# Sampled attention sums: products written with the ten sampled rows innermost, two heads per reduction

**Profiler page.** The page is one execution under the profiler, slowest core; times in us unless marked ns, Lnnn a source line. Parts: engine busy times, 40 slices in busy tenths (PEclk is TensorE's granted clock), DMA queues, the critical chain, the costliest instruction groups (busy, mean ns, idle before and its releaser), DMA issues. The chain is left out here.

```text
span 3952.7 us, 39404 instructions
## 1 busy us (share of the span) xinstructions
PE 3427.8 (87%) x13568; PEld 1880.8 (48%) x13568; DVE 2308.9 (58%) x3962; ACT 1322.7 (33%) x1694; POOL 1375.3 (35%) x1381
## 2 busy tenths in 40 slices
PE   8999699999899899869999989998949737796976
PEld 6777444444478644333333327783323213333444
DVE  4442466666443466567888847666857744654552
ACT  2111055555420055504555543003515403241332
POOL 1111000000000000025666651775434777777740
PEclk9999799999899899979999999998979968898987
DMA  6554512221241322143344424435324444222210
GB/s 201 151 159 129 123 33 48 48 46 21 83 150 43 89 66 53 34 103 81 86 97 101 84 67 171 121 85 154 89 76 127 103 119 123 75 56 82 53 51 14
DMA packets 337823, 355.08 MB, mean 90 GB/s; under 512 B 207904, under 2 KB 215008, under 8 KB 337264
## 3 DMA queue, kind: packets, MB, share of 16 engines
q1 hardware_dynamic: 269232, 210.17, 20.1%
q0 software_dynamic: 55168, 136.70, 13.0%
q10 hardware_dynamic: 13248, 5.95, 0.6%
HBM read 255.91 MB, written 96.76 MB: 89 GB/s over the span
## 5 line engine op out<-in xcount | busy, mean ns | idle before, releaser
L518 POOL DMA_INDIRECT smp_rows<-table,smp_idx x1280 | 1294.5, 1011 | 1120.5 <-issue 445.1
L1229 DVE TENSOR_REDUCE cross_mx<-cross_ps_a 128x1 f32<-128x512 f32 x1024 | 659.9, 687 | 284.5 <-PE cross_ps_a L1082 263.3
L1199 ACT ACTIVATE cross_p<-cross_ps_b 128x1024 f32<-128x1024 f32 x512 | 510.3, 1022 | 479.4 <-PE cross_ps_b L1103 477.1
L1092 PE MATMUL cross_ps_o<-cross_p,cross_v 128*33 128x512 f32 x2048 | 514.8, 602 | 0.1
L1082 PE MATMUL cross_ps_a<-cross_kst,cross_qst 96*128 96x512 f32 x1024 | 394.1, 452 | 71.2 <-DVE cross_oT L1284 51.5
L1103 PE MATMUL cross_ps_b<-cross_qst,cross_kst 97*128 97x512 f32 x1024 | 331.4, 425 | 2.6 <-PE cross_ps_o L1092 2.6
L1082 PEld LDWEIGHTS cross_ps_a<-cross_kst,cross_qst 96*128 96x128 f32 x1024 | 193.0, 197 | 283.1 <-DVE cross_mx L1229 115.9
L743 POOL IOTA self_pos_i<- 128x640 int32 x1 | 1.6, 1620 | 923.0 <-POOLq L86 923.0
L1103 PEld LDWEIGHTS cross_ps_b<-cross_qst,cross_kst 97*128 97x128 f32 x1024 | 171.8, 190 | 220.0 <-issue 197.7
L1229 DVE TENSOR_REDUCE self_mx<-self_ps_a 128x1 f32<-128x512 f32 x256 | 164.9, 687 | 103.0 <-PE self_ps_a L1082 99.3
L1092 PEld LDWEIGHTS cross_ps_o<-cross_p,cross_v 128*33 128x33 f32 x2048 | 86.4, 109 | 203.8 <-issue 190.6
(11 more groups left out here) (465 smaller groups left out, 5677.4 us busy)
## 6 DMA issues: line engine op xcount, KB each, us to landing
smp_rows<-table,smp_idx POOLq DMA_INDIRECT x1280
table<-proj_kv POOLq DMA_DIRECT2D x32, 512.0 KB, 8.7
cross_kst<-k_hi SPq DMA_DIRECT2D x64, 256.0 KB
moe_raw<-in_L_ffn_W_experts SPq DMA_DIRECT2D x16, 1024.0 KB
v<-proj_vo POOLq DMA_DIRECT2D x8, 1056.0 KB, 5.8
cross_v<-v SPq DMA_DIRECT2D x32, 264.0 KB, 6.5
proj_x<-in_ctxT SPq DMA_DIRECT2D x8, 1024.0 KB
k_hi<-proj_kh POOLq DMA_DIRECT2D x8, 1024.0 KB, 4.8
```

The costliest lines, as they stand in the source:

```text
L518: pool.indirect_dma_start(self.rows[u][:, s, :], None, table, bass.IndirectOffsetOnAxis(self.idx[u][:, s:s + 1], 0)).then_inc(self.gathere ...
L1092: mm = pe.matmul(ps_o[u % 2][64 * i:64 * i + V1, :], v[u][:, s if KT == 1 else 2 * s + i, :], p[s % PR][:, i * HALF:(i + 1) * HALF], start ...
L1199: act.activation(p[s % PR][:, :], ps_b[s % 2][:, :], ACT.Exp, scale=SCALE).then_inc(exp_done[s % 2], 1)
L1229: dve.tensor_reduce(mx[:, a, i:i + 1], ps_a[i][:, :], X, ALU.max).then_inc(a_free[i], 1)
```

**Timings so far.**

- time, median of 3 runs: 3965.91 us (3960.89 to 3968.0)
- the profiled execution's own time: 3954.49 us
- its span: 3952.7 us
- TensorE (PE) busy: 3427.8 us, 87%
- VectorE (DVE) busy: 2308.9 us, 58%; 466.49 of it with the products of the samples
- GpSimd (POOL) busy: 1375.3 us, 35%; 1280 gathers, 1294.5
- granted TensorE clock, mean: 0.921
- score matmuls (L1103) of the first cross attention, no samples beside it: start 489.9 to 1029.5 us
- the same matmuls of the second cross attention, with halves 0 to 7 beside it: start 1790.9 to 2348.4 us

**Computes.**

```python
off = (Qp @ Woff.T + boff)                 # per query: 16 heads x NK=5 offsets
ix  = f(ref + off + loc)                   # fractional positions
i0, dx = floor(ix), ix - floor(ix);  w0, w1 = 1 - dx, dx
sk = 0.5 * (w0 * gather(Kh, i0) + w1 * gather(Kh, i0 + 1))
sv = 0.5 * (w0 * gather(Vh, i0) + w1 * gather(Vh, i0 + 1))
attn = softmax(einsum('bhqd,bhqkd->bhqk', Qh / sqrt(HD), sk))
ctx  = einsum('bhqk,bhqkd->bhqd', attn, sv)          # the sampled sums
out  = ctx @ Wo.T + bo
```

**Change tried.** The product of V rows and weights is written into the same buffer with the order of its last two axes turned (per head 32 groups of 10 neighbouring elements, instead of 10 rows of 32). The multiply walks its inputs as before and writes with a step of ten elements. The sum over the ten then reads neighbouring elements. In the pieces one reduction takes two heads in place of one, so a half has 20 pieces instead of 24 and, per two heads, 2 instructions instead of 3. In `output`, instruction counts stay. The score products (`scores`, pieces 0 to 7) stay as they are.

```diff
-    PIECES, SCORED = 24, 10
+    PIECES, SCORED = 20, 10
...
-            h, part = 2 * ((k - 12) // 3), (k - 12) % 3
-            prod = self.prod[:, h % 4:h % 4 + 2, :, :]
+            h, part = 2 * ((k - 12) // 2), (k - 12) % 2
+            r = slice(h, h + 2)
+            prod = self.turned(h % 4, 2)
             if part == 0:
-                r = slice(h, h + 2)
                 a = self.a10[:, r, :, :].rearrange("p h k m -> p h (k m)").unsqueeze(3).to_broadcast([P, 2, 2 * NK5, HD])
-                steps.did(dve.tensor_tensor(prod, kv[:, r, :, 1, :], a, ALU.mult))
+                steps.did(dve.tensor_tensor(prod.rearrange("p h d s -> p h s d"), kv[:, r, :, 1, :], a, ALU.mult))
             else:
...
-                h += part - 1
-                steps.did(dve.tensor_reduce(self.target(n)[:, h * HD:(h + 1) * HD],
-                                            prod[:, part - 1, :, :].rearrange("p s d -> p d s"), X, ALU.add))
+                steps.did(dve.tensor_reduce(self.target(n)[:, h * HD:(h + 2) * HD].rearrange("p (h d) -> p h d", h=2),
+                                            prod, X, ALU.add))
...
+    def turned(self, h, nh):
+        return self.prod[:, h:h + nh, :, :].rearrange("p h s d -> p h (s d)").rearrange("p h (d s) -> p h d s", d=HD)
...
-            go(dve.tensor_tensor(self.prod[:, :, :, :], kv[:, r, :, 1, :], a10[:, r, :, :].rearrange("p h k m -> p h (k m)")
+            prod = self.turned(0, HS // 2)
+            go(dve.tensor_tensor(prod.rearrange("p h d s -> p h s d"), kv[:, r, :, 1, :], a10[:, r, :, :].rearrange("p h k m -> p h (k m)")
...
-                                 self.prod[:, :, :, :].rearrange("p h s d -> p h d s"), X, ALU.add))
+                                 prod, X, ALU.add))
```

**Outcome.** Run time stayed within half a per cent, up by 0.44%.

| | before | after |
|---|---|---|
| time, median of 6 runs | 3963.91 us (3959.75 to 3968.0) | 3982.1 us (3975.7 to 3984.41) |
| ratio | | 1.0044, 95% interval 1.0031 to 1.0056 |
| span of the profiled execution | 3952.7 us | 3981.7 us |
| VectorE busy | 2308.9 us | 2301.0 us |
| GpSimd busy with the 1280 gathers | 1294.5 us | 1339.8 us |

The two traces are 29 us apart where the medians are 18 apart: the traced execution before, at 3954.49 us, was quicker than any of the timed ones. So stages are compared by traces, the sum by medians.

The account below looks back on a forecast made before the run. TensorE was taken to set the pace in the attentions, a chain mostly through TensorE in the last feed-forward part; -5 - 4 - 3 + 6 = -6 us, from 3966 to 3960, range 3946 to 3975 in 8 cases of 10.

Parts of the forecast that it names:

- If the multiply's spread writes cost nothing: Condition for the sums' gain: 0.89 us per sum in the last part, 0.63 us per two heads in the pieces.
- the strongest way to a slower time: Spread writes cost like scattered reads: multiply 1.50 to about 2.4 us, gain eaten, gather waits remain, about 3974 us.
- 3 x 2 x 0.89 = 5.3 us: Last feed-forward part: two sums in each of three passes, in the chain between experts and decoder, each 0.89 us shorter.
- Might return 4: Second cross attention: samples cost 18 us, of which a quarter less VectorE work might return 4 us.
- The 2 to 4 us hoped for in the mixture and the self attention: Mixture and self attention: may give 2 to 4 us together.
- 4 to 10 us given back: Second cross attention: halves take 49 us, forty gathers about 52, so VectorE waits for rows, partly shared by TensorE.

**Why the prediction was wrong.**

Predicted were 3960 us (3946 to 3975), with a small gain or none as the likeliest; measured were 3982.1, against 3963.9 before. The main cause: the multiply that writes with a step of ten elements lost all that the sums won, and held up GpSimd's gathers longer, so that no gain was left to pay for gathers that now came late. With only the order of these writes undone (products written one element after the other, "flat", so that the sums read neighbours but not the ten that belong together), the changed kernel took 3948.8 us, 14 less than the kernel before beside it.

- **"If the multiply's spread writes cost nothing": this step failed, and with it the sum.** The multiply of 1280 elements rose from 1491 to 2452 ns, the one of 640 from 821 to 1323. The sum of 1280 fell from 2377 to 1486. Together 3938 ns against 3868: the cost moved from the scattered reads to the scattered writes. Over the whole kernel VectorE spent 262.9 us on these products and sums, before 267.9; with flat writes it was 199.3. The prediction named this as the strongest way to a slower time, and sized the multiply rightly (about 2.4 us), but took the other case for the likelier one without a row to bear it out. The rows that were read had no write with a large step; those of the sums showed that a scattered read takes VectorE 1.6 times as long, and that was the nearest price.
  The Trainium skill ("SBUF — State Buffer", under "Door 1: The DMA port swizzle") says that SBUF, the on-chip memory, is reached in lines of 16 bytes and that each step to a new line costs extra; a step of ten 4-byte elements always leaves the line, and the 2452 ns agree with that.
- **"3 x 2 x 0.89 = 5.3 us" in the last part: right for writes that cost nothing.** In the kernel before, TensorE's three waits for the experts' output were 4.7, 5.1 and 4.7 us; with flat writes they were 2.8, 2.9 and 2.9, 6 us less in all. With spread writes they stayed at 4.8, 4.9 and 4.9.
- **"Might return 4" in the second cross attention: nothing.** With the work of a half over 24 places, a head takes 35.5 to 35.9 us with spread, flat or former products alike, and in the kernel before TensorE is busy for 505 of 510 us there: VectorE doesn't set the pace. The 2 to 4 us hoped for in the mixture and the self attention were not priced by themselves.
- **"4 to 10 us given back" to waits for gathers: right mechanism, too small for the stage, about right for the whole.** With the change's 20 places a half is used up in some 49 us; 40 gathers took 52 to 55 us each time. VectorE stood up to 6.4 us at the first product of a half, TensorE up to 6.0 us behind it, and three heads grew from 35.6 to 44.4, 42.6 and 41.8 us: 25 us lost in this stage, as in the traces of the other two kernels with 20 places and all gathers. Much of it is paid back in later waits, which begin earlier or are shorter because the gathers of this stage are done 40 us sooner. What was left of the 25 us, comparing medians with 20 and with 24 places, was 11 us with spread writes (3982 and 3971), 6 with the former products and nothing measurable with flat ones (3948.8 and 3950.1).
- **Not seen at all: a multiply of two tiles holds up GpSimd, and a slower one for longer.** Beside 31 or 32 of the 34 large multiplies a gather ends only 0.7 to 0.8 us after the multiply does; this was so before, at 14 us over the usual 0.95 us per gather in all, and grew to 48. The 1280 gathers together took 1339.8 us instead of 1294.5. It is felt where gathers end a stage: at the end of the second mixture TensorE's wait for the next stage's keys rose from 12.2 to 18.6 us. The slower path in the prediction counted the longer multiply and the gathers' waits, so it stopped at 3974.
  The Trainium skill ("SBUF — State Buffer", under "SBUF: two separate sides") says that VectorE and GpSimd share one pair of ports, which an instruction of VectorE with two inputs in this memory can hold for its whole length against a GpSimd instruction that reads this memory. The traces agree: flat and spread multiplies, with two inputs, both held the gather beside them, and the former sums, with one input, held none (31 gathers that ran wholly within such a sum took 0.95 us each).

That the late gathers carry part of the loss was tried directly: with six of the halves gathering 32 of their 40 groups of rows, and all else as in the change, the kernel took 3962.4 us against 3965.7 before (ratio 0.9996, 0.9987 to 1.0006), and the second cross attention 561.9 us instead of 582.6. What 48 gathers fewer save by themselves was not tried, so part of these 20 us may not be the price of lateness. How the 18 us divide is less sure: 20 places with the former products cost 6 us, spread writes with 24 places 5, both 18; the intervals of some 4 us leave open whether the two reinforce each other. Of some 33 us between the change and the same kernel with flat writes, some 12 were followed to single waits: 6 in the last part's three, 6 at the end of the second mixture. Where the rest arises isn't shown.

**What to carry to other kernels.**

Turning a product so that its sum reads neighbours only pays if the turned write is cheaper than the scattered read; price the write from a row, and where there is none, take the scattered read's price for it. When work is packed tighter on one engine, compare its new pace with that of the engine that feeds it: here 49 us per half against 52 to 55, with the feeder's pauses of up to 13 us in the timeline before as the whole margin. Such a feeder's instructions can be held up by the engine that it feeds, so price them in the mix and not alone: here a gather of 0.95 us took up to 3.0 beside a slow multiply. And an engine that works in order passes a wait for data on to everyone behind it, so the first piece of a new half may be better placed a little late than early; no run here tried that.

**What the runs showed of the hardware.**

A stall of TensorE costs more than its length. It ran at a granted clock of 1.00 through this stage before; after the change the stretches with a stall show (windows view: us, busy and count of each engine, granted clock, DMA share, GB/s):

```profile
1930.00:2000.00 70.00, 62.96 (x236) 24.65 (x236) 55.65 (x90) 31.32 (x35) 54.16 (x54) 0.95 0.43 95
...
2200.00:2262.00 62.00, 57.41 (x216) 22.24 (x216) 49.38 (x81) 28.28 (x32) 47.68 (x49) 0.94 0.43 96
```

After 6.0 us of idling, a pair of score matmuls that had taken 0.62 us took 1.39, and four of the next kind 1.92 instead of 1.05, at a granted clock of 0.50 from 1938 to 1942 us, that is the lower of the engine's two clock levels (1.2 instead of 2.4 GHz). The head with this stall was 8.8 us longer.

A write with a step of ten elements cost VectorE 1.6 times the time of a plain one (2452 against 1491 ns), about what a read with a step of 32 elements cost (2377 against 1486).

A gather's instruction on GpSimd waits for the end of a multiply on VectorE that reads two tiles. In every trace 29 to 32 of the 34 multiplies of V rows with 1280 elements had a gather beside them that ended after them, 0.82 us after plain ones and 0.70 us after spread ones (medians), instead of after its usual 0.95 us. Sums of 2.4 us, which read one tile, held none: 31 gathers in the kernel before ran wholly within one, and took 0.95 us each.
